# The weighted edge sum of a graph layer: steps of two edge tiles instead of one

**Profiler page.** How to read it: one execution, slowest core, us unless ns; L and a number is a source line. 1 busy time by engine, 2 the same in 40 slices (tenths; PEclk the granted TensorE clock), 3 DMA queues, 4 the chain that set the end, 5 groups by cost and what they waited for, 6 DMA issues and landing times. The chain is left out here.

```text
span 6469.6 us, 120068 instructions
## 1 busy us (share of the span) xinstructions
PE 5364.0 (83%) x23872; PEld 4080.4 (63%) x23873; DVE 3938.9 (61%) x11893; ACT 2198.1 (34%) x5533; POOL 3111.0 (48%) x2794
## 2 busy tenths in 40 slices
PE   1789998899979999799968979777777648888797
PEld 1678887788868888688856758444444423334546
DVE  4756665566645665444454434677777787777573
ACT  2545555455545555344413321222222210000121
POOL 1424442344415444255540000577777648888562
PEclk9989999999989999899989989778888779999898
DMA  7646653566626655366651002799999935553001
GB/s 206 123 89 121 123 118 73 110 119 120 119 68 118 121 118 102 85 126 125 121 139 39 0 17 71 235 315 313 311 311 313 289 101 167 167 165 97 7 1 44
DMA packets 591956, 874.88 MB, mean 135 GB/s; under 512 B 75842, under 2 KB 464720, under 8 KB 590404
## 3 DMA queue, kind: packets, MB, share of 16 engines
q1 hardware_dynamic: 401092, 525.74, 26.4%
q0 software_dynamic: 189408, 334.38, 26.2%
q10 hardware_dynamic: 1312, 13.16, 0.5%
HBM read 582.92 MB, written 290.14 MB: 135 GB/s over the span
## 5 line engine op out<-in xcount | busy, mean ns | idle before, releaser
L1489 POOL DMA_INDIRECT edge_sums<-both_e_comb,both_e_sidx x600 | 958.0, 1597 | 1313.1 <-ACT both_e_comb L1537 761.6
L2071 POOL DMA_INDIRECT scores_rows<-kv_d,scores_idx x832 | 813.4, 978 | 907.4 <-ACT scores_idx L1243 654.7
L2121 PE MATMUL scores_qe_ps<-Q,scores_hotT 125*128 x1664 | 702.4, 513 | 272.9 <-DVE scores_prod L2134 236.5
L1285 POOL TENSOR_TENSOR sum_wr<-sum_rows,MK_SC 128x264 f32<-128x264 f32 x832 | 590.2, 720 | 186.9 <-DMA sum_rows<-v_steps_d 101.6
L1298 PE MATMUL sum_sums_ps<-sum_wr,sum_hot 128*125 128x264 f32 x1664 | 540.9, 423 | 146.6 <-POOL sum_wr L1285 128.7
L784 PE MATMUL both_hid_ps<-both_hbT,m_W 128*128 128x250 f32 x2400 | 611.9, 377 | 6.6 <-ACT both_hbT L682 6.6
L806 PE MATMUL both_ff_ps<-m_W,both_gelu 128*125 128x256 f32 x2400 | 616.4, 379 | 0.4
L2121 PEld LDWEIGHTS scores_qe_ps<-Q,scores_hotT 125*128 125x128 f32 x1664 | 317.7, 238 | 467.3 <-issue 447.7
L1298 PEld LDWEIGHTS sum_sums_ps<-sum_wr,sum_hot 128*125 128x125 f32 x1664 | 247.2, 186 | 440.0 <-POOL sum_wr L1285 350.5
L1489 POOL DMA_INDIRECT edge_sums<-last_e_comb,last_e_sidx x200 | 318.1, 1590 | 362.4 <-ACT last_e_comb L1537 177.8
L806 PEld LDWEIGHTS both_ff_ps<-m_W,both_gelu 128*125 128x125 f32 x2400 | 425.6, 187 | 53.4 <-ACT both_gelu L706 1.6
(11 more groups left out here) (620 smaller groups left out, 11116.0 us busy)
## 6 DMA issues: line engine op xcount, KB each, us to landing
v_steps_d<-scores_rows SPq DMA_DIRECT2D x208, 528.0 KB
sum_rows<-v_steps_d SPq DMA_DIRECT2D x208, 528.0 KB, 3.5
both_e_rows<-xn_d SPq DMA_DIRECT2D x600, 128.0 KB, 3.8
both_e_srow<-src_steps SPq DMA_DIRECT2D x75, 512.0 KB, 6.3
last_e_rows<-xn_d SPq DMA_DIRECT2D x200, 128.0 KB, 5.4
both_qin<-q_d SPq DMA_DIRECT2D x75, 250.0 KB
q_d<-both_q SPq DMA_DIRECT2D x75, 250.0 KB
scores_rows<-kv_d,scores_idx POOLq DMA_INDIRECT x832
```

What stands on the lines that cost most here:

```text
L1285: pool.tensor_tensor(heads(wr[:, slot, :]), heads(rows[:, u // LOAD, u % LOAD, :]), w.unsqueeze(2).to_broadcast([EP, H1, HEAD + 1]), ALU.m ...
L1489: pool.indirect_dma_start(self.acc[u % REPLICAS], bass.IndirectOffsetOnAxis(ap=self.sidx[:, b, u:u + 1], axis=0), self.comb[:, b % self.de ...
L2071: pool.indirect_dma_start(rows[:, u, :], None, kv_d, bass.IndirectOffsetOnAxis(ap=idx[:, u // 4, u % 4:u % 4 + 1], axis=0)).then_inc(ring[ ...
L2121: pe.matmul(qe[:, u % 4, 0:D], hotT[:, u % 2, :], tile_of(Q, n[u % 4]), start=True, stop=True).then_inc(s["q_ps"], 1)
```

**Old kernel.**

- median of 3 runs: 6471.87 us (6468.69 to 6480.28)
- profiled execution: 6471.31 us, span 6469.6 us, mean granted clock 0.93
- TensorE busy: 5364.0 us (83%)
- VectorE busy: 3938.9 us (61%)
- GpSimd busy: 3111.0 us (48%)
- ScalarE busy: 2198.1 us (34%)
- DMA: 874.88 MB, mean 135 GB/s

**Reference program.**

```python
score = jnp.einsum('ehd,ehd->eh', q[dst], k[src]) * rel_pri / sqrt_dk
m = jax.ops.segment_max(score, dst, num_segments=n)
ex = jnp.exp(score - m[dst])
z = jax.ops.segment_sum(ex, dst, num_segments=n)
attn = ex / z[dst]
agg = jax.ops.segment_sum(v[src] * attn[:, :, None], dst, num_segments=n)
```

**Modification.** A step of the new sum pass takes two neighbouring edge tiles (a *pack*; 391 packs) and one node tile: 391 + 50 - 1 = 440 steps. Its two products go to one PSUM bank before one addition. The score pass stores each step by itself, to the place of its edge tile (a step that is not the last of its tile stores to a spare place). A new phase `sum_tables` makes the tables for this: pack and node tile of each step, the store places, and the destinations relative to the node tile, gathered and transposed. In the sum pass ScalarE makes the one-hots as relu(1 - |target - node|), VectorE weighs every fourth step, GpSimd the others. The loops turn 40 steps at a time.

```diff
 def edge_sum(...):
+        def weigh(eng, u, c):
+            w = weights[:, bass.ds(c, PACK), :].rearrange("p k h -> p (k h)")
+            return eng.tensor_tensor(packed(wr[:, u % SUM_SLOTS]), packed(rows[:, u % SUM_SLOTS]),
+                                     w.unsqueeze(2).to_broadcast([EP, PACK * H1, HEAD + 1]), ALU.mult)
...
         def _(sp):
             def loads(j):
-                for k in range(per):
-                    if not isinstance(j, int):
-                        hold(sp, s["weighted"], UNROLL * (j - 1) + (k + 1) * LOAD)
-                    sp.dma_start(rows[:, k].rearrange("p s d -> p (s d)"),
-                                 v_d[bass.ds(per * j + k, 1)].rearrange("a p n -> (a p) n")).then_inc(s[f"in{k}"], 16)
+                for u in range(SUM_TURN):
+                    if u % QUAD == 0:
+                        c = four_of(sp, regs, pack, at(j, u), ETILES - PACK)
+                    if later(j, u, SUM_SLOTS):
+                        wait_weighed(sp, j, u - SUM_SLOTS, hold)
+                    sp.dma_start(rows[:, u % SUM_SLOTS], v_d[bass.ds(c[u % QUAD], PACK)].rearrange("k p d -> p k d")
+                                 ).then_inc(s[f"in{u % SUM_SLOTS}"], 16)
...
         def _(pool):
+                for u in range(SUM_TURN):
+                    if u % QUAD == more:
+                        continue
+                    wait_for_rows(pool, j, u, hold)
+                    if later(j, u, SUM_SLOTS):
+                        hold(pool, s["summed"], at(j, u) - SUM_SLOTS + 1)
+                    weigh(pool, u, c[u % QUAD]).then_inc(s["weighted"], 1)
...
+        def _(act):
+            def distances(j, i):
+                for k in range(2 * PACK):
+                    last = act.activation(apart[:, i % 4, k, :], T["nodes"][:], ACT.Abs, scale=-1.0,
+                                          bias=target[:, k % PACK, bass.ds(at(j, 2 * i + k // PACK), 1)])
+                last.then_inc(s["apart"], 1)
+            def matrices(j):
+                for i in range(units):
+                    distances(j, i + 1)
+                    act.wait_ge(s["apart"], units * j + i + 1)
+                    act.activation(hot[:, 2 * i % SUM_SLOTS:2 * i % SUM_SLOTS + 2].rearrange("p s k n -> p (s k) n"),
+                                   apart[:, i % 4], ACT.Relu, bias=G["ones"][:, 0:1], scale=-1.0).then_inc(s["hot"], 1)
...
         def _(pe):
+                    for k in range(PACK):
+                        mm = pe.matmul(sums[0:TP, slot, 0:VW], hot[:, slot, k, :], wr[:, slot, k, :],
+                                       start=(k == 0), stop=(k == PACK - 1))
+                    mm.then_inc(s["summed"], 1)
...
         def _(v):
+                for i in range(quads):
+                    n = [held_in(r, NT - 1) for r in n_regs]
+                    ahead = i + 1
+                    if not (final and ahead >= quads):
+                        weigh_fourth(j + u // SUM_TURN, u % SUM_TURN, c)
+                    for u in range(QUAD):
+                        add(j, QUAD * i + u, n[u])
...
+def sum_tables(nc, G, T):
+        def _(pool):
+            for k in range(SUM_BLOCKS):
+                pool.indirect_dma_start(got[:, k, :], None, packs, bass.IndirectOffsetOnAxis(ap=k_i[:, k:k + 1], axis=0)
+                                        ).then_inc(T["packs_gathered"], 16)
...
+        def _(v):
+            for k in range(SUM_BLOCKS):
+                link(v.scalar_tensor_tensor(out=less[:], in0=last[:], scalar=sf[:, k:k + 1], in1=every[:],
+                                            op0=ALU.is_lt, op1=ALU.mult, accum_out=c[:, k:k + 1]))
...
+            v.tensor_tensor(place[:], nf[:], ef[:], ALU.add).then_inc(s["placed"], 1)
...
 def edge_scores(...):
         def _(pool):
-                    if u % LOAD == 0:
-                        hold(pool, s[f"saved{u // LOAD}"], 16 * j + 16)
+                    hold(pool, s[f"saved{u}"], 16 * j + 16)
...
         def _(sp):
-                    for u in range(LOAD):
-                        hold(sp, ring[k * LOAD + u], 16 * j + 16)
-                    sp.dma_start(v_d[bass.ds(saves * j + k, 1)].rearrange("a p (s d) -> (a p) s d", d=VW),
-                                 rows[:, k * LOAD:(k + 1) * LOAD, D:KV]).then_inc(s[f"saved{k}"], 16)
+                    if u % 4 == 0:
+                        place = load_four(nc, sp, regs, place_row, UNROLL * j + u, PLACES - 1)
+                    hold(sp, ring[u], 16 * j + 16)
+                    sp.dma_start(v_d[bass.ds(place[u % 4], 1)].rearrange("a p d -> (a p) d"), rows[:, u, D:KV]
+                                 ).then_inc(s[f"saved{u}"], 16)
```

More of the change, by code:

```diff
@@ L129, in build @@
             T = dict(src=step("step_src", [EP, STEP_COLS]), rel=step("step_rel", [EP, STEP_COLS]),
-                     nodes=step("nodes", [EP, TP]), gathered=G["semaphore"]("sched_gathered"))
+                     nodes=step("nodes", [EP, TP]), gathered=G["semaphore"]("sched_gathered"),
+                     packs_gathered=G["semaphore"]("packs_gathered"))
             prelude(nc, G, T, edges)
@@ L1007, in prelude @@
     row_d = G["dram"]("step_row_d", [STEP_BLOCKS, 128], I32)
+    G["last_steps"] = G["dram"]("last_steps", [1, ETILES])
     G["src_steps"], G["step_nodes"], G["step_edges"] = G["dram"]("src_steps", [STEP_COLS, EP], I32), n_d, e_d
@@ L1078, in _ @@
                 sp.dma_start(dst.rearrange("k p -> p k"), src[:], allow_slow_non_contiguous=True).then_inc(s["stepd"], 16)
+            sp.dma_start(G["last_steps"], ends[0:1, :]).then_inc(s["stepd"], 16)
             sp.wait_ge(gathered, 16 * 2 * STEP_BLOCKS)
             sp.dma_start(G["src_steps"].rearrange("(k p) e -> p k e", p=128), got["src"][:]).then_inc(s["stepd"], 16)
-            sp.wait_ge(s["stepd"], 64)
+            sp.wait_ge(s["stepd"], 80)
         @block.vector
@@ L1227 @@
 SUM_SLOTS = 8
+PACK, PACKS = 2, 391
+SUMS = PACKS + NT - 1
+SUM_BLOCKS, SUM_TURN, QUAD = 4, 40, 4
+PLACES = ETILES + NT
 SUM_LAG = 4
@@ L1251, in edge_sum, with at, later, packed @@
     hold = G["hold"]
-    per = UNROLL // LOAD
-    sems = dict(hot=0, weighted=0, summed=SUM_SLOTS, added=SUM_SLOTS, cleared=0, **{f"in{k}": 0 for k in range(LOADED)})
+    turns, more = SUMS // SUM_TURN, QUAD - 1
+    sems = dict(table=0, target=0, apart=0, hot=0, weighted=0, weighted_v=0, summed=0, added=0, cleared=0,
+                **{f"in{k}": 0 for k in range(SUM_SLOTS)})
     with phase(nc, "sum1", sems) as (block, s, sb, ps):
-        rows = sb("rows", [EP, LOADED, LOAD, VW])
-        hot = sb("hot", [EP, UNROLL, TP])
-        wr = sb("wr", [EP, SUM_SLOTS, VW])
-        sums = ps("sums", SUM_SLOTS)
+        rows, wr = (sb(n, [EP, SUM_SLOTS, PACK, VW]) for n in ("rows", "wr"))
+        apart, hot = sb("apart", [EP, 4, 2 * PACK, TP]), sb("hot", [EP, SUM_SLOTS, PACK, TP])
+        fourth = sb("fourth", [1, SUM_BLOCKS * 128 // QUAD], I32)
+        pack, tile = (sb(n, [1, SUMS + QUAD], I32) for n in ("pack", "tile"))
+        target = sb("target", [EP, PACK, SUMS])
+        sums = ps("sums", SUM_SLOTS)
+        def at(j, u):
+            return SUM_TURN * j + u
+        def later(j, u, n):
+            return not isinstance(j, int) or at(j, u) >= n
+        def packed(t):
+            return t.rearrange("p k (h e) -> p (k h) e", e=HEAD + 1)
+        def weigh(eng, u, c):
+            w = weights[:, bass.ds(c, PACK), :].rearrange("p k h -> p (k h)")
+            return eng.tensor_tensor(packed(wr[:, u % SUM_SLOTS]), packed(rows[:, u % SUM_SLOTS]),
+                                     w.unsqueeze(2).to_broadcast([EP, PACK * H1, HEAD + 1]), ALU.mult)
+        def wait_for_rows(eng, j, u, how):
+            how(eng, s[f"in{u % SUM_SLOTS}"], 16 * (SUM_TURN // SUM_SLOTS * j + u // SUM_SLOTS) + 16)
+        def wait_weighed(eng, j, u, how):
+            if u % QUAD == more:
+                how(eng, s["weighted_v"], SUM_TURN // QUAD * j + u // QUAD + 1)
+            else:
+                how(eng, s["weighted"], more * (SUM_TURN // QUAD * j + u // QUAD) + u % QUAD + 1)
+        def plain(eng, sem, value):
+            eng.wait_ge(sem, value)
+        def turned(eng, body):
+            body(0)
+            with eng.Fori(1, turns - 1) as j:
+                body(j)
+            body(turns - 1)
+        def four_of(eng, regs, row, first, top):
+            eng.load(regs, row[0:1, bass.ds(first, 4)])
+            return [nc.s_assert_within(eng.snap(r), 0, top, skip_runtime_bounds_check_because="sum_tables() clamps them")
+                    for r in regs]
@@ L1260, in _ @@
         @block.sync
         def _(sp):
-            def loads(j):
-                for k in range(per):
-                    if not isinstance(j, int):
-                        hold(sp, s["weighted"], UNROLL * (j - 1) + (k + 1) * LOAD)
-                    sp.dma_start(rows[:, k].rearrange("p s d -> p (s d)"),
-                                 v_d[bass.ds(per * j + k, 1)].rearrange("a p n -> (a p) n")).then_inc(s[f"in{k}"], 16)
```

(212 more changed lines are left out.)

**Estimate beforehand.** GpSimd was taken to bound the sum pass at 1.15 us per step, 515 us with its loads at the start. Sum: 6472 - 175 (sum pass) + 30 (tables) + 10 (score pass) = 6337 us, range 6275 to 6410.

**Outcome.** The kernel now needs 3.4% less time.

The kernel after takes 6251.41 us (median of 4), the kernel before 6474.44 us: a ratio of 0.9657, 95% interval 0.964 to 0.9673, or 223 us less. The prediction was 6337 us with a range of 6275 to 6410: the right side, but 86 us too slow and outside the range.

A forecast was written before the change was run, and what follows sets the result against it.

The forecast's parts named there:

- The score pass: Score pass: same bytes and packets but four times as many stores, at a DMA share of 0.97; may lose about 10 us.
- VectorE's fourth: Sum pass: VectorE's weighing of every fourth step, from SBUF, should hold GpSimd up by some 0.5 us.
- GpSimd's price: Sum pass: GpSimd's 528-column weighing about 1.3 us, from a 512-column addition of 1268 ns; 4.4 us per four steps.
- The engine named as the slowest: Sum pass: GpSimd at 1.1 us per step, with TensorE, ScalarE and VectorE close beneath.
- engines that do not mesh: Sum pass: four engines this close will not mesh perfectly, so 1.15 us per step was taken instead of 1.1.
- The table phase: New phase alone between barriers: loads, small VectorE operations, a gather, transposes and a store; put at 30 us.
- The loads: Sum pass: loads move 119 MB, 370 us at the score pass's rate of 312 GB/s, so DMA does not bind.

**Why the prediction was wrong.**

Forecast were 135 us less; 223 were measured (6474.4 to 6251.4 us).

- **Main cause.** GpSimd, whose weighing set the pace of the sum pass, has far less to do. Two edge tiles per step leave 440 weighings instead of 832, and ScalarE's one-hots took away what made the weighing slow, VectorE's one-hots, as the forecast had said in part. A single tile held GpSimd for 0.83 us a step; a pair takes it 1.04 us when it weighs them all. In steps: with the one-hots moved to ScalarE alone, the kernel before took 6391.4 us (83 less) and GpSimd's weighing fell from a mean of 720 to 630 ns; with the wide steps, their tables and stores too, but GpSimd weighing all, 6264.6 us (127 less); with VectorE's fourth as well, 6251.4 us (13 less). Together the sum pass fell from 692 to 449 us. Of the wide steps' 147 us in the sum pass (614.8 to 467.3), 63 are GpSimd's busy time (518.65 to 455.41 us) and 84 time in which it stood idle; why it no longer does was not tried.
- **The step that failed: GpSimd's price.** The forecast took 1.3 us for a weighing of 528 columns, from an addition of 512 columns (1268 ns), and 4.4 us for a group of four steps. It measured 1.067 us alone and 1.212 on average beside VectorE's weighing, so three of them are 3.6 us. The 0.5 us per group that the forecast added for VectorE's weighing was about right: 3 x (1.212 - 1.067) is 0.44 us. The trace before held a row of the same kind of operation, a tile times a factor repeated over each head, at 512 columns:

```profile
L2609 POOL TENSOR_TENSOR sl_W<-slassign_lg,slassign_z 125x512 f32<-125x512 f32 x50 | 52.2, 1043 | 126.2 <-DVE slassign_z L2592 126.2
```

  Scaled to 528 columns it gives an estimate of 1.075 us. From 264 to 528 columns the weighing grew by (1067 - 630) / 264 = 1.66 ns per column; the other 190 ns or so of a weighing did not grow, which is why one wide operation is cheaper than two narrow ones. The Trainium skill, "GPSIMD Engine Reference", section 3.1, puts a two-input operation at about 2.6 cycles per element, and section 1 the clock at 1.2 GHz; an estimate from that page is 1.14 us for 528 columns. The measured 1.067 is lower, and it decides.
- **The engine named as the slowest was wrong too.** The forecast had GpSimd set the pace, and 0.05 us added for engines that do not mesh. In the kernel after it is VectorE: four additions of 0.43 us, 0.21 us of waiting for itself between them, a weighing of 1.1 us and a gap of about 0.5 us ahead of it, 3.9 us for four steps. With each addition cut to half its columns (430 to 293 ns) the kernel took 6215.2 us, 36 less; with TensorE's second product cut to half, 6251.4 us, nothing less. The forecast counted VectorE's operations, but neither the waits between them nor the gap. The pace was 0.98 us per step, not 1.15, and the sum pass took 449 us, not 515: 66 of the 86 us that the forecast was off. The forecast put TensorE at 0.5 us per product, 1.0 per step, though the row it took from the trace before gives 0.65 per product, and ScalarE at 0.85 us per step without a row for its short activations. They were busy for 0.94 (413.84 / 440) and 0.91 us (398.40 / 440), so both held, the first by luck.
- **VectorE's fourth** was to be held against its contention with GpSimd, and that was right: beside it GpSimd's weighing takes 1.212 us on average instead of 1.067, and VectorE's own 1118 ns in the median where its shortest takes 708. What it brings is small: with GpSimd weighing all, the kernel took 13 us more in the medians and the sum pass 18 more in the traces. With single steps it is a loss: 6555.9 us against 6391.4 without it.
- **The table phase** was put at 30 us and took 29.
- **The score pass** was to lose 10 us by four times as many stores and was 8 us shorter from first to last gather, at a DMA share of 0.98. Another 18 us of the miss. It is no chance of one trace: this stretch took 1065.7 to 1071.4 us in the four kernels traced with four steps to a store and 1057.7 to 1061.2 us in the four with single stores. Whether the single stores did it, by freeing each slot on its own, was not tried; the granted clock of the pass was higher too, 0.84 to 0.86 instead of 0.81 to 0.82.
- **The loads** were held not to bind, and they did not: with half of each addition left out the same loads ran at 304 GB/s, against 273 in the kernel after over the same 320 us. At 304 the DMA share was 0.99, so there is little room behind them.

**What to carry to other kernels.**

Price an operation from a row of its own kind (same engine, same pattern of operands), not from one of like size. When work is moved between engines that stand close together, lay out the in-order engine's whole turn, waits for itself and register gaps included: VectorE was busy for 71% of the sum pass (313.86 of 445 us) and yet set its pace. A wider step can pay in two ways: fewer operations carry their fixed part, and the gaps between them are fewer (63 and 84 us on GpSimd here). Moving a fourth of the work to a second engine paid 13 us here, and lost 164 us with the narrow step.

**What the hardware showed that was not expected.**

- Fetching registers late is dear: with VectorE's registers fetched at the head of each group of four steps instead of one group early, the kernel took 6594.4 instead of 6555.9 us.
- Leaving a quarter of TensorE's columns out of a pass in which it was busy for 93% of the time (413.84 of 445 us) changed the time by nothing that can be measured: 6251.4 us both times. A busy share this high was no proof of the bound.
- TensorE, ScalarE, GpSimd and DMA can be recorded as busy together almost without a break: with half of each addition left out their busy shares were 0.99 to 1.00 over 320 us.
